# The store of normalised rows moves from SyncE to ScalarE, and late weights are asked for one tile earlier

## The diff under test

ScalarE issues the store of the normalised rows, as the first item of its list and with a lag of two tiles; SyncE's list is left with `load_x` alone. The four late weights (`wo`, `gw`, `wsh`, `dsh`), which are first read after the attention stage, are asked for behind the loads of tile 2 and no longer behind those of tile 3 (A_SLOTS is 3).

```diff
-                if isinstance(t, int) and t == A_SLOTS:
+                if isinstance(t, int) and t == 2:
                     for dst, src in ((wo, w_o), (gw, gate_w), (wsh, w_shared), (dsh, d_shared)):
                         sp.dma_start(dst[:, :, :], src).then_inc(S["late_in"], 16)
 
-            def store_h(t, n, u):
-                sp.wait_ge(S["h_ready"], t + 1)
-                sp.dma_start(rows_of(h_dram, t), hs[:, u, :]).then_inc(h_stored[u], 16)
-
-            walk(sp, TILES, [(load_x, 0), (store_h, 3)], A_SLOTS)
+            walk(sp, TILES, [(load_x, 0)], A_SLOTS)
...
-            tail = walk(act, TILES, [(hT_out, 3), (v_out, 4)], A_SLOTS, hold=True)
+            def store_h(t, n, u):
+                act.wait_ge(S["h_ready"], t + 1)
+                act.dma_start(rows_of(h_dram, t), hs[:, u, :]).then_inc(h_stored[u], 16)
+
+            tail = walk(act, TILES, [(store_h, 2), (hT_out, 3), (v_out, 4)], A_SLOTS, hold=True)
```

## The computation

```python
x = layer_norm(x, g1, b1)                       # patches, 2304 x 768
x = jnp.einsum('bnp,pd->bnd', x, W_mlp) + b_mlp # 2304 x 256
h = layer_norm(x, g2, b2)                       # the normalised rows
...
q, k, v = split(h @ w_qkv)                      # 16 heads of 16
h = _layernorm(h + attention(q, k, v) @ w_o)
h = _layernorm(h + moe(h))                      # 64 experts, 6 per row, and a shared one
```

## Baseline

| | us |
|---|---|
| median of 3 runs | 776.63 |
| lowest and highest | 773.25, 777.06 |
| the profiled execution's own time | 778.56 |
| its span | 776.7 |
| 0 to 20 us: TensorE, DVE busy; clock; DMA share | 11.25, 6.54; 1.00; 0.72 |
| 33 to 60 us: TensorE, DVE busy; clock; DMA share | 22.69, 13.54; 0.96; 0.66 |
| 60 to 90 us: TensorE, DVE busy; clock; DMA share | 23.68, 14.13; 1.00; 0.66 |
| 105 to 115 us: TensorE, ScalarE busy; clock; DMA share | 8.21, 5.49; 1.00; 0.22 |

### Profiler output for the unedited kernel

The page is one execution under the profiler, slowest core; times in us unless marked ns, Lnnn a source line. Parts: engine busy times, 40 slices in busy tenths (PEclk is TensorE's granted clock), DMA queues, the critical chain, the costliest instruction groups (busy, mean ns, idle before and its releaser), DMA issues.

```text
span 776.7 us, 18234 instructions
## 1 busy us (share of the span) xinstructions
PE 644.0 (83%) x4372; PEld 530.3 (68%) x4373; DVE 448.5 (58%) x1611; ACT 303.1 (39%) x634; POOL 419.7 (54%) x495
## 2 busy tenths in 40 slices
PE   5777789999987786766733999999999999996585
PEld 4666666777775675655612878878888888885463
DVE  3744437888864887887742454544554455554474
ACT  0112145566553767666401333333333333332022
POOL 2445536666670477777770454555555555556121
PEclk9999999999996889999756999999999999999698
DMA  7666627565552334342232567676666665553795
GB/s 257 212 211 210 208 70 194 158 150 145 143 135 90 89 124 138 121 132 99 98 107 76 169 208 235 185 242 188 215 210 214 203 183 159 166 156 110 282 370 207
DMA packets 85817, 133.36 MB, mean 172 GB/s; under 512 B 13585, under 2 KB 65041, under 8 KB 85777
## 3 DMA queue, kind: packets, MB, share of 16 engines
q1 hardware_dynamic: 67152, 91.32, 40.1%
q0 software_dynamic: 13440, 36.83, 12.8%
q10 hardware_dynamic: 5184, 4.72, 1.8%
HBM read 134.21 MB, written 54.83 MB: 243 GB/s over the span
## 4 chain that ended last, share of the span: by engine, by line
PE 26%; issue 26%; SPq 17%; POOL 15%; DVE 6%; DMA 6%; ACT 3%; POOLq 0%; DVEq 0%; ACTq 0%
PE bank L1271 7%; SPq L432 6%; SPq L424 5%; POOL shared L507 5%; SPq L103 4%; PE bank L1215 4%; PE bank L1287 3%; POOL dispatched_rows L527 3%; POOL rs L478 3%; DMA shared<-patches 3%; POOL sc L515 2%; PE bank L1081 2%; PE bank L1249 2%; ACT dsp L645 2%; DMA xe<-dispatched_rows 2%
## 5 line engine op out<-in xcount | busy, mean ns | idle before, releaser
L537 POOL DMA_INDIRECT expert_rows<-shared,ids x172 | 164.9, 959 | 147.0 <-DVE shared L1040 116.2
L1271 PE MATMUL bank<-shared,pr 128*128 x688 | 163.6, 381 | 0.0
L1271 PEld LDWEIGHTS bank<-shared,pr 128*128 128x128 f32 x688 | 124.7, 191 | 13.6
L1030 DVE TENSOR_SCALAR kept_ids<-xe,lowest,cst 128x1 uint32<-128x1 uint32 x172 | 39.1, 269 | 158.9 <-ACT pr L660 158.9
L527 POOL DMA_INDIRECT dispatched_rows<-dsp,desti x108 | 106.3, 984 | 32.6 <-issue 31.7
L478 POOL TENSOR_TENSOR rs<-ve,minus_half 128x1 f32<-128x1 f32 x72 | 42.3, 588 | 124.8 <-DVE ve L727 123.1
L654 ACT ACTIVATE pr<-bank 128x512 f32<-128x512 f32 x86 | 51.3, 597 | 107.8 <-PE bank L1249 107.7
L1287 PE MATMUL bank<-shared,pr 128*128 x344 | 88.4, 380 | 0.0
L660 ACT ACTIVATE pr<-bank 128x256 f32<-128x256 f32 x86 | 33.0, 383 | 99.2 <-PE bank L1271 99.2
L1249 PE MATMUL bank<-cst,xe 128*128 128x128 f32 x344 | 53.5, 279 | 18.2 <-DMA xe<-dispatched_rows 17.8
L1249 PEld LDWEIGHTS bank<-cst,xe 128*128 128x128 f32 x344 | 42.1, 143 | 31.7 <-issue 14.7
(11 more groups left out here) (168 smaller groups left out, 1192.4 us busy)
## 6 DMA issues: line engine op xcount, KB each, us to landing
shared<-w_moe SPq DMA_DIRECT2D x172, 384.0 KB
xe<-dispatched_rows SPq DMA_DIRECT2D x172, 129.0 KB
shared<-expert_rows SPq DMA_DIRECT2D x18, 768.0 KB, 6.4
dispatched_rows<-xe SPq DMA_DIRECT2D x65, 129.0 KB, 3.0
shared<-patches_t SPq DMA_DIRECT2D x18, 384.0 KB, 3.5
shared<-patches SPq DMA_DIRECT2D x18, 384.0 KB, 4.1
shared<-v_rows SPq DMA_DIRECT2D x96, 72.0 KB
expert_rows<-shared,ids POOLq DMA_INDIRECT x172
```

The costliest lines, as they stand in the source:

```text
L537: pool.indirect_dma_start(ys, bass.IndirectOffsetOnAxis(ap=ids2[:, u, i:i + 1], axis=0), ye[:, u, i, :], None).then_inc(y_sent[u], 16)
L1271: last = pe.matmul(banks[2 + u % 2][:, i * 2 * INTER:(i + 1) * 2 * INTER], xeT[:, u % 2, i, c, :], w[:, c * 2 * INTER:(c + 1) * 2 * INTER] ...
```

## Forecast, written ahead of the run

The prediction took the first stage as bound by SyncE's store holding back loads, then by a 9.2 us two-tile loop through ScalarE and TensorE. A 7 us gain less 1.5 to 2 gave 5 us: 772 us, range 766 to 777.

## On the chip

The kernel now needs 0.56% less time.

The changed kernel takes 773.32 us (median of 11 runs, 771.17 to 776.12), the kernel before 777.06 us over its 11 runs. The ratio is 0.9944, with a 95% interval of 0.9924 to 0.9963: by the ratio 4.4 us less, 2.9 to 5.9 by its interval (the two medians are 3.7 us apart).

What follows compares the result with a forecast made beforehand.

Steps and rivals of the forecast that it cites:

- SyncE's store holds the loads back, two tiles take 9.7 us: First stage, before: next patches are requested only after the store three tiles back; 4.96 + 3.74 + about 1, 4.85 each.
- The new loop of 3.74 + 1.3 + 4.2 = 9.2 us for two tiles: First stage, after: scaling 3.74, ScalarE's store issue and copies 1.3, TensorE's work on a tile 4.2; 4.6 us each.
- The gain of 0.54 us a tile, 7 us in all: First stage, steady part: 5.14 us a tile becomes 4.6, over 13 tiles.
- 1.5 to 2 us given back at the end of the stage: End of first stage: last turns come 1.3 us later each and the first scores hang on ACT; 1.5 to 2 us lost.
- Nothing counted for the start: Loading of tile 4: late weights leave that stretch, but TensorE's turn waits there for other things; no gain or loss counted.
- The way to the other side, ScalarE's wait and a dip of the clock on every tile: First stage: full 1.3 us wait every tile, 0.5 us a tile more, last tiles add 3; 782 us; slower, chance 0.10.

Runs made afterwards that it cites:

- the three kernels in which the turn hardly waits: Kernel before with SyncE's store lagging four tiles (0.9811); changed kernel with ScalarE's store lagging three (0.9802), or put behind both copies (0.9792).
- the lag of three: The changed kernel with ScalarE's store lagging three tiles in place of two; 759.97 us, ratio 0.9802 to the kernel before.

## Afterwards

### Why the prediction was right in its sum and missed in its parts

**The main cause.** In the first stage, which projects the 18 tiles, SyncE before the change issued the store of the normalised rows and the loads of the next patches from one ordered list, so each load stood behind a store whose rows weren't ready, and DVE (VectorE) waited 32.7 us for patches between 33 and 105 us. Moving the store ended that (0.2 us), and the kernel went from 777.06 to 773.32 us, ratio 0.9944 (0.9924 to 0.9963). With the move of the store alone the ratio was 0.9959 (0.9934 to 0.9984), with the late weights alone 0.9997 (0.9968 to 1.0025). That it is the wait ahead of the load, and not the engine that issues the store, is shown by leaving the store on SyncE and letting it lag four tiles in place of three: 762.28 us, ratio 0.9811, and 1.0 us of waiting for patches. The Trainium skill ("DMA: Bandwidth & Descriptors", Issuing engines are not separate DMA queues) says that transfers run on the same DMA engines whichever engine starts them; the traces fit that, with 3.90 us a tile from SyncE and 3.89 from ScalarE, though TensorE sets the pace in both.

**Why only half a per cent.** The move put a new wait of the same kind on ScalarE. It took up the store of tile t + 1 first and the copy of tile t's turned rows second, so the copy waited for the scaled rows of t + 1, and TensorE's next turn (its transposing of a tile's scaled rows) waited for the copy. VectorE's idle time only changed its cause: it waited 32.8 us for TensorE's projections in the same stretch. With the store put behind the copies in the same list, and the lag and everything else as changed, the kernel took 759.97 us, ratio 0.9792: 4.54 us a tile became 3.89. So the new wait costs up to 12.7 us of what the move could have brought in this stage: 8.4 between the sums of tiles 4 and 17, 2.3 in the first tiles, 2.0 at the end of the stage. Of the 2.3 a part is a slower TensorE clock in that profile; with the store moved and the late weights left where they were, the stage took 11.1 us more than in the kernel with the store behind the copies. In the changed kernel a copy at 66.51 us, whose input had been ready since 64.0, began right behind the store issued at 66.03. The Trainium skill ("PSUM — Partial Sum Buffer", Engine vs sequencer instructions) says that ScalarE's queue is strictly first in, first out; the trace agrees, with this copy.

Step by step, where a tile's sum is VectorE's adding of the bias to its projections and its turn is TensorE's transposing of its scaled rows:

- *SyncE's store holds the loads back, two tiles take 9.7 us.* Right in the mechanism, and near in size. Measured 65.03 us from the sum of tile 4 to that of tile 17, 5.00 a tile, 10.0 for two.
- *The new loop of 3.74 + 1.3 + 4.2 = 9.2 us for two tiles.* Right as a loop, and as a sum: 9.23. Of its parts, from the sum to the end of the scaling took 3.76; from there (65.85) to TensorE's turn (67.39) 1.54 in place of 1.3; and from the turn to the next sum 3.93 in place of 4.2. The last two misses cancel.
- *The gain of 0.54 us a tile, 7 us in all.* Too large. The 5.14 us a tile it was reckoned from came from 72 us divided by 14 tiles, a stretch that reached past the last projection; the prediction's own chain gave 4.85. From sum to sum it was 5.00 before and 4.54 after: 0.46, over 13 tiles 6.0 us. Some of this may not be the change's: before, TensorE fell to a clock of 0.50 from 94 to 96 us and took 3.83 us for one tile's projections in place of 2.75, and the kernel with only the late weights moved, which has the same waits and no such dip, took 4.82 a tile.
- *1.5 to 2 us given back at the end of the stage.* Right: from the last sum to the first scores 15.6 us in place of 13.6, and 13.6 again in the three kernels in which the turn hardly waits (14.3 with the late weights alone).
- *Nothing counted for the start.* This is the step that failed. ScalarE's wait begins with the first tile: TensorE stood idle 3.99 us before its second turn, where it had been 2.78, and 4.01 and 3.93 in two more profiles with the same wait. So 1.2 us are lost each time. From the first projection to the sum of tile 4 it was 23.1 us in place of 20.7, and 22.8 in a second profile of the changed kernel: 2.4 and 2.1 us lost. The 1.2 and 0.9 us beyond the late turn are a slower clock, 0.50 (1.2 GHz) over the 5 us from that turn where it had been 0.66; the twelve projections of tile 4 took 4.61 us in place of 3.75. This second part doesn't follow from the wait alone: with the store moved by itself the gap was 3.93 us, yet the projections took 3.12 us and 0.9 us were lost in all.
- So the first stage gave 99.4 - 97.8 = 1.6 us, 1.9 in the second profile, and not 5. Up to the last matmul of the attention another 1.4 and 1.2 us came, which the prediction didn't have. In the kernel before, the granted clock from 115 to 135 us was 0.91, in the changed one 1.00. That makes 3.0 us, within the intervals of both comparisons of the changed kernel (ratios 0.9944 and 0.9968, or 4.4 and 2.5 us). That the forecast of 772 us came out near the measured 773.32 is in part luck: a gain set 1 us too high and a loss of 2.4 at the start that was left out were in part made good by this, and by the width of the measurement.
- *The way to the other side, ScalarE's wait and a dip of the clock on every tile.* It didn't come. Both kernels dip at the start, the changed one for longer; from 60 to 90 us the granted clock was 1.00 in both, and from 90 to 105 us it was 0.89 before and 1.00 in the changed one.

**What stays open.** Why the first tiles of the changed kernel ran at the lower clock for longer isn't settled. The late weights asked for early may have a part, as the kernel with the store alone lost 0.9 us there, but two other kernels with them asked for early (the lag of three, and the store behind the copies) took 5.6 us from the second turn to the sum of tile 4, no more than the kernel before. How much of the 1.6 to 1.9 us of the first stage is the change's is uncertain too: against the kernel with only the late weights moved, whose stage took 98.1 us, it would be 0.3 to 0.6. Whether the attention stage's 1.2 to 1.4 us belong to the change isn't settled. Its granted clock dipped in the kernel before and in the one with the late weights alone (0.91), which have the old order, but also in the one with the store alone (0.92), which has the new. The stretch behind the attention differs by up to 5.8 us between the eight profiles and isn't explained.

### What to carry to other kernels

An engine that issues transfers has one ordered list, and every wait in it holds up all that stands behind it. Before moving a store off an engine, look at what it is made to wait for there, and give it more lag, which here brought 1.9% with one number. Where it is moved, put it behind the items that are ready earlier: ahead of them and behind them differed by 13 us here. A lag of one tile more, ahead of them, is the same order of steps and gave the same time, so write the order out before counting the two as different remedies. And read the rate of a stage from one event of a tile to the same event of another, not from a window divided by a count.

### What was not expected of the hardware

In all eight profiles a gap of 2.76 to 4.01 us before TensorE's second turn is followed by the lower clock. In the kernel before (2.78 us) it was 0.50 from 32 to 34 us and 1.00 again from 36; in the changed kernel (3.99 us) it was 0.50 from 34 to 38 us and 1.00 again from 40. A gap of 2.48 us before the turn at 92.92 us in the kernel before was followed by 0.50 from 94 to 96 us.

How long the lower clock lasted doesn't follow the length of the gap. The twelve projections of tile 4, which take 2.75 us at 1.00, took 3.75 us after a gap of 2.78 and 4.38 after one of 2.76 (only the late weights moved), but 4.61 after one of 3.99 (changed) and 3.12 after one of 3.93 (only the store moved). So the 1.2 us between the two gaps had become 2.4 us by the sum of tile 4 in one profile, 2.1 in the second, and 0.9 with the store moved by itself.

The Trainium skill ("TensorE: Matmul & The Clock Gate", What's actually happening) has 1.2 and 2.4 GHz as the two levels. The projections' 4.61 us against 2.75 fit that: the ratio is 1.7 and not 2, since the clock was back at the full level for the end of them (0.50 from 34 to 38 us, 0.69 from 38 to 40, 1.00 from 40).

In the steady part TensorE idled too, 1.61 us before the turn at 63.58 us, for one, and from 60 to 90 us the granted clock was 1.00.
